# Graph network kernel: mask, maximum and residual of the edge phase on other engines, and a new order of TensorE's work in the layer steps

## The diff under test

In the layer steps, the logits of a beat are issued ahead of the transposes, products and sweep of that beat, and a sweep piece is issued as two halves in different beats. In the edge phase, TensorE no longer adds the penalty; DVE adds it while it takes a chunk to SBUF, without a maximum, and takes the maximum of the row in a pass of its own. POOL, after its product of tile t, adds the bias to the residual tile of t, which DVE did. One DVE operation on one column becomes a tensor_scalar. The stores of the output and the reloads of the residual go from SP's queue to ACT's, so that SP's queue has only the loads of adj.

```diff
@@ -785,13 +785,15 @@
                 nc.tensor.matmul(psL[n % 2][:, 0:w], lhs, kh2[:, cols], start=True, stop=False)
                 nc.tensor.matmul(psL[n % 2][:, 0:w], lhs, kl2[:, cols], start=False, stop=True).then_inc(S["lg_done"], 1)

-            def sweep(i):
+            def sweep(i, half):
                 t, p = divmod(i, NPIECE)
+                middle = (PIECES[p] + PIECES[p + 1]) // 2
+                blocks = range(middle, PIECES[p + 1]) if half else range(PIECES[p], middle)
                 acc = psS[t % 2][:, 0:SN]
                 whole = psS[t % 2][:, 0:SN + SX]
                 if s == 1 and t == 0:
                     pe.wait_ge(S["x2_ready"], p + 1)
-                if p == 0:
+                if p == 0 and half == 0:
                     if t >= 2:
                         pe.wait_ge(S["sa_free"], t - 1)
                     nc.tensor.matmul(whole, ident[:], s_op[:, t, 0:SN + SX], start=True, stop=False)
@@ -802,15 +804,16 @@
                         for k in range(KC):
                             nc.tensor.matmul(acc, xT[:, t % 2, k * P:(k + 1) * P], u12[:, k, :], start=False, stop=False)
                 pe.wait_ge(slab_in[i % NSLAB], 16 * (i // NSLAB + 1))
-                for j in range(PIECES[p], PIECES[p + 1]):
+                for j in blocks:
                     ins = nc.tensor.matmul(acc, slab[:, i % NSLAB, j - PIECES[p], :], s_op[:, j, 0:SN], start=False, stop=(j == NT - 1))
                 if s == 0:
                     pe.wait_ge(strip_in[i % 2], 16 * (i // 2 + 1))
-                    for j in range(PIECES[p], PIECES[p + 1]):
+                    for j in blocks:
                         k = j - PIECES[p]
                         ins = nc.tensor.matmul(psS[t % 2][:, SN + j:SN + j + 1], strip[:, i % 2, k * P:(k + 1) * P], s_op[:, 0, D:SN],
                                                start=False, stop=(j == NT - 1), skip_group_check=True)
-                ins.then_inc(S["slab_used"], 1)
+                if half:
+                    ins.then_inc(S["slab_used"], 1)

             def claim(kind, i):
                 v = PLACE[kind, i]
@@ -887,6 +890,10 @@
                 logits(n)
             for g in range(TRIPLES + 1):
                 for b in range(BEATS):
+                    if g + 1 < TRIPLES:
+                        loads = len(roles(g + 1))
+                        for n in due(b, 34 - 9 * loads, 34, NCH * loads):
+                            logits(3 * NCH * (g + 1) + n)
                     if g >= 1:
                         first = 3 * NGRP * (g - 1)
                         quads = NGRP * len(roles(g - 1))
@@ -905,14 +912,10 @@
                                     mix_attended(t)
                                 if after == 4:
                                     project(t)
-                    if g + 1 < TRIPLES:
-                        loads = len(roles(g + 1))
-                        for n in due(b, 34 - 9 * loads, 34, NCH * loads):
-                            logits(3 * NCH * (g + 1) + n)
                     if g < TRIPLES:
                         first = 12 if s == 1 and g == 0 else 3
-                        for i in due(b, first, BEATS - 1, NPIECE * len(roles(g))):
-                            sweep(3 * NPIECE * g + i)
+                        for i in due(b, first, BEATS - 1, 2 * NPIECE * len(roles(g))):
+                            sweep(3 * NPIECE * g + i // 2, i % 2)


 def flat(ap):
@@ -1156,13 +1159,11 @@
         em = sb("e_rows", [P, 3, NPAD], F32)
         adj = sb("e_adj", [P, 3, NPAD], F32)
         pen = sb("e_pen", [P, 2, NPAD], BF16)
-        identb = sb("e_identb", [P, P], BF16)
         wh = sb("e_wh", [P, 4, CH], F16)
         wl = sb("e_wl", [P, 4, CH], F16)
         xr = sb("e_xr", [P, 2, D], F32)
         bias = sb("e_bias", [P, D], F32)
         o = sb("e_out", [P, 2, D], F32)
-        mx = sb("e_mx", [P, 3, NCH], F32)
         nb, den = (sb("e_" + n, [P, 3], F32) for n in ("nb", "den"))
         fac = sb("e_fac", [P, 2], F32)
         natt = sb("e_natt", [P, NT], F32)
@@ -1170,7 +1171,7 @@
         na = {n: sem("e_node_" + n) for n in ("cut", "top", "all_top", "shift", "exps", "total", "inverse", "done")}
         S = {n: sem("e_" + n) for n in (
             "bias_in", "lg_done", "lg_free", "nb_ready", "exp_done", "w_ready", "tr_done", "hi_done", "lo_done",
-            "ax_done", "fac_ready", "xr_ready", "out_ready", "zero", "identb", "pen_ready")}
+            "ax_done", "fac_ready", "xr_ready", "out_ready", "zero", "pen_ready")}
         adj_in = [sem(f"e_adj_in{i}") for i in range(3)]
         xr_in, stored = ([sem(f"e_{n}{i}") for i in range(2)] for n in ("xr_in", "stored"))
         c.callback(cleared)
@@ -1183,16 +1184,9 @@
                 sp.dma_start(adj[:, t], adjR[t]).then_inc(adj_in[t], 16)
             for t in range(2):
                 sp.dma_start(xr[:, t], x1_d[:, t, :]).then_inc(xr_in[t], 16)
-            for t in range(NT):
-                if t + 3 < NT:
-                    sp.wait_ge(S["w_ready"], t + 1)
-                    sp.dma_start(adj[:, t % 3], adjR[t + 3]).then_inc(adj_in[t % 3], 16)
-                sp.wait_ge(S["out_ready"], t + 1)
-                sp.dma_start(out[:, t, :], o[:, t % 2]).then_inc(stored[t % 2], 16)
-                if t + 2 < NT:
-                    sp.dma_start(xr[:, t % 2], x1_d[:, t + 2, :]).then_inc(xr_in[t % 2], 16)
-            for u in range(2):
-                sp.wait_ge(stored[u], 16 * (NT // 2))
+            for t in range(NT - 3):
+                sp.wait_ge(S["w_ready"], t + 1)
+                sp.dma_start(adj[:, t % 3], adjR[t + 3]).then_inc(adj_in[t % 3], 16)

         @block.gpsimd
         def _(pool):
@@ -1206,6 +1200,10 @@
                 pool.wait_ge(adj_in[t % 3], 16 * (t // 3 + 1))
                 pool.wait_ge(S["exp_done"], t + 1)
                 nc.gpsimd.tensor_tensor(em[:, t % 3], em[:, t % 3], adj[:, t % 3], ALU.mult).then_inc(S["w_ready"], 1)
+                if t == 0:
+                    pool.wait_ge(S["bias_in"], 16)
+                pool.wait_ge(xr_in[t % 2], 16 * (t // 2 + 1))
+                nc.gpsimd.tensor_tensor(xr[:, t % 2], xr[:, t % 2], bias[:], ALU.add).then_inc(S["xr_ready"], 1)

         @block.scalar
         def _(act):
@@ -1216,6 +1214,12 @@

             act.wait_ge(na["shift"], 1)
             nc.scalar.activation(natt[:], natt[:], ACT.Exp, bias=col[:, 2:3], accum_out=col[:, 3:4]).then_inc(na["exps"], 1)
+            def store(t):
+                act.wait_ge(S["out_ready"], t + 1)
+                act.dma_start(out[:, t, :], o[:, t % 2]).then_inc(stored[t % 2], 16)
+                if t + 2 < NT:
+                    act.dma_start(xr[:, t % 2], x1_d[:, t + 2, :]).then_inc(xr_in[t % 2], 16)
+
             act.wait_ge(S["zero"], 1)
             exponent(0)
             for t in range(NT):
@@ -1228,13 +1232,18 @@
                     nc.scalar.activation(wh[:, n % 4, 0:w], psT[n % 4][:, 0:w], ACT.Copy).then_inc(S["hi_done"], 1)
                     if q == 1 and t + 1 < NT:
                         exponent(t + 1)
+                    if q == 4 and t >= 1:
+                        store(t - 1)
+            store(NT - 1)
+            for u in range(2):
+                act.wait_ge(stored[u], 16 * (NT // 2))

         @block.vector
         def _(dve):
             def penalty(t):
                 dve.wait_ge(adj_in[t % 3], 16 * (t // 3 + 1))
                 if t >= 2:
-                    dve.wait_ge(S["lg_done"], NCH * (t - 1))
+                    dve.wait_ge(S["lg_free"], NCH * (t - 1))
                 nc.vector.tensor_scalar(pen[:, t % 2, 0:N], adj[:, t % 3, 0:N], 0.0, NEG_BIG, ALU.is_le, ALU.mult).then_inc(S["pen_ready"], 1)

             def take(t, ch):
@@ -1243,20 +1252,20 @@
                 if ch == 0 and t >= 3:
                     dve.wait_ge(S["tr_done"], NGRP * (t - 2))
                 dve.wait_ge(S["lg_done"], n + 1)
-                nc.vector.tensor_scalar(em[:, t % 3, ch * CH:ch * CH + w], psL[n % 2][:, 0:w], 1.0, None, ALU.mult, ALU.max,
-                                        accum_out=mx[:, t % 3, ch:ch + 1]).then_inc(S["lg_free"], 1)
+                if ch == 0:
+                    dve.wait_ge(S["pen_ready"], t + 1)
+                cols = slice(ch * CH, ch * CH + w)
+                nc.vector.tensor_tensor(em[:, t % 3, cols], psL[n % 2][:, 0:w], pen[:, t % 2, cols], ALU.add).then_inc(S["lg_free"], 1)

             def highest(t):
                 dve.wait_ge(S["lg_free"], NCH * (t + 1))
-                nc.vector.tensor_reduce(nb[:, t % 3:t % 3 + 1], mx[:, t % 3], AX.X, ALU.max, negate=True).then_inc(S["nb_ready"], 1)
+                nc.vector.tensor_reduce(nb[:, t % 3:t % 3 + 1], em[:, t % 3, 0:N], AX.X, ALU.max, negate=True).then_inc(S["nb_ready"], 1)

             def finish(t):
                 u = t % 2
                 nc.vector.reciprocal(fac[:, u:u + 1], den[:, t % 3:t % 3 + 1]).then_inc(S["fac_ready"], 1)
-                dve.wait_ge(xr_in[u], 16 * (t // 2 + 1))
```

(15 more changed lines are left out.)

## The program it belongs to

```python
# first network, twice
logits = Q @ W2 @ K.T                      # 3327 x 3327
keep   = the largest entries of each row until their softmax sums to 0.9
A      = softmax(where(keep, logits, -inf))
Xf = Rf @ Xf;  Xb = Rb @ Xb;  Xa = A @ Xa  # Rf, Rb: adj + I, scaled by row and column sums
Z  = Z + (Xf @ U1[s] + Xb @ U2[s] + Xa @ U3[s])
...
# second network
h = x @ edge_w
e = where(adj > 0, h @ h.T, -9e15)
edge_att = softmax(e, axis=1)
node_att = softmax(x @ node_w, axis=0)
out = x + adj * (node_att * edge_att) @ (x @ weight) + bias
```

## The kernel as it stood

| | |
|---|---|
| time, median of three | 4098.3 us (4093.86 to 4099.82) |
| profiled execution | time 4103.59 us, span 4101.8 us |
| busy over the span | PE 75%, DVE 89%, ACT 73%, POOL 9% |
| first step, 100 to 1550 us | DVE 1441.39 of 1450 us, PE 1084.76 us, granted clock 0.88 |
| second step, 1750 to 3250 us | DVE 1446.52 of 1500 us, PE 1154.41 us, granted clock 0.89 |
| edges, 3500 to 3750 us | PE 221.82 of 250 us, DVE 170.19 us, ACT 69.71 us, POOL 72.25 us, granted clock 0.99 |
| edges, 3500 to 4000 us | 526 of the 676 products of line 1338 (26 per tile); DVE's take of a chunk (line 1246) 650 ns and 83 ns for its accumulator |
| one DVE pass over 3327 fp32 columns with two operands (line 658) | 3682 ns, 684 of them |

### One profiled run, no edit

One profiled execution on the slowest core, in us unless ns is written; L12 is line 12 of the kernel. 1 busy time (PEld: TensorE's weight loads), 2 busy tenths in 40 slices (PEclk: granted clock), 3 DMA queues, 4 the chain that ended last, 5 costly groups with the idle time before them and its releaser, 6 DMA issues. The chain is left out here.

```text
span 4101.8 us, 41817 instructions
## 1 busy us (share of the span) xinstructions
PE 3071.6 (75%) x14330; PEld 2114.4 (52%) x14330; DVE 3651.9 (89%) x4924; ACT 2989.3 (73%) x3969; POOL 360.4 (9%) x430
## 2 busy tenths in 40 slices
PE   5567778787687875288687877968789246988888
PEld 4356656566565664135354443534445244666666
DVE  6999999999999997899999999999989675666666
ACT  6999999999999921799999999999991022222232
POOL 2000000000000000000000000000000063322222
PEclk8689989899898987699898998989899678999999
DMA  2112122221221220311111111111111052122221
GB/s 85 59 51 95 51 70 75 70 83 53 79 75 61 84 69 16 128 55 32 41 43 32 44 34 43 34 39 39 38 45 39 11 176 97 59 82 92 78 78 47
DMA packets 108901, 254.26 MB, mean 62 GB/s; under 512 B 11984, under 2 KB 47888, under 8 KB 105360
## 3 DMA queue, kind: packets, MB, share of 16 engines
q1 hardware_dynamic: 89968, 224.32, 17.0%
q10 hardware_dynamic: 18720, 27.27, 1.8%
HBM read 217.47 MB, written 34.08 MB: 61 GB/s over the span
## 5 line engine op out<-in xcount | busy, mean ns | idle before, releaser
L658 DVE SCALAR_TENSOR_TENSOR s_dump<-s_rows,s_mid 128x3327 bf16<-128x3327 f32 x684 | 2518.2, 3682 | 0.7 <-issue 0.2
L608 ACT ACTIVATE s_adump<-s_rows,s_mid 128x3327 bf16<-128x3327 f32 (+1 forms) x304 | 933.6, 3071 | 9.9
L613 ACT ACTIVATE s_adump<-s_rows,s_mid 128x3327 bf16<-128x3327 f32 (+1 forms) x304 | 930.0, 3059 | 5.6 <-ACT s_xa_out L506 2.8
L806 PE MATMUL bank<-x,s_slab 128*128 128x512 f32 x1352 | 620.3, 612 | 0.0
L849 PE MATMUL bank<-hb,s_wT 128*128 128x256 f32 x1352 | 358.8, 410 | 126.0 <-ACT s_wT L497 126.0
L849 PE MATMUL bank<-xab,s_wT 128*128 128x256 f32 x1352 | 350.5, 404 | 115.7 <-ACT s_wT L497 115.7
L806 PEld LDWEIGHTS bank<-x,s_slab 128*128 128x128 f32 x1352 | 267.4, 198 | 319.4 <-issue 313.3
L1228 ACT ACTIVATE e_wh<-bank 128x512 f16<-128x512 f32 (+1 forms) x182 | 102.4, 565 | 445.8 <-PE bank L1327 445.7
L497 ACT ACTIVATE s_wT<-bank 128x512 f32<-128x512 f32 (+1 forms) x364 | 201.2, 553 | 285.5 <-PE bank L838 285.5
L838 PE MATMUL bank<-ident,s_rows 128*128 128x128 f32 x1352 | 224.6, 292 | 171.6 <-DVE s_rows L678 171.6
L849 PEld LDWEIGHTS bank<-hb,s_wT 128*128 128x128 f32 x1352 | 259.6, 203 | 176.8 <-ACT s_wT L497 82.1
(11 more groups left out here) (171 smaller groups left out, 4646.2 us busy)
## 6 DMA issues: line engine op xcount, KB each, us to landing
s_slab<-adjT_dram SPq DMA_DIRECT2D x104, 448.0 KB, 3.9
e_adj<-adjR_dram SPq DMA_DIRECT2D x26, 1664.0 KB, 7.1
s_slab<-adjT_dram SPq DMA_DIRECT2D x104, 384.0 KB, 3.5
strip<-adjR_dram SPq DMA_DIRECT2D x52, 448.0 KB, 3.5
strip<-adjR_dram SPq DMA_DIRECT2D x52, 384.0 KB, 3.3
su_d<-s_su_out ACTq DMA_DIRECT2D x26, 256.0 KB, 2.1
zu_d<-s_zu_out ACTq DMA_DIRECT2D x26, 256.0 KB, 2.0
sx_d<-s_sx_out ACTq DMA_DIRECT2D x26, 256.0 KB, 2.0
```

The costliest lines, as they stand in the source:

```text
L608: nc.scalar.activation(adump[:], row(g, 2), ACT.Sign, bias=st(mid, g, 2), accum_out=cnt[:]).then_inc(S["a_eval"], 1)
L613: nc.scalar.activation(adump[:], row(g, 2), ACT.Relu, bias=st(mid, g, 2), accum_out=gap[:]).then_inc(S["a_eval"], 1)
L658: nc.vector.scalar_tensor_tensor(out=dump[:], in0=row(g, r), scalar=st(mid, g, r), in1=row(g, r), op0=ALU.is_gt, op1=ALU.mult, accum_out=s ...
L806: ins = nc.tensor.matmul(acc, slab[:, i % NSLAB, j - PIECES[p], :], s_op[:, j, 0:SN], start=False, stop=(j == NT - 1))
```

## Forecast, written ahead of the run

The prediction took TensorE to bound the edge phase and DVE the layer steps. From 4098 us it took 79 us for the edge phase and 30 us for the steps: 3989, say 3990 us, range 3955 to 4035.

## On the chip

New time over old: 0.9682, so faster.

The changed kernel takes 3967.5 us (3966.17 to 3969.12) against 4099.1 us for the kernel before, timed beside it: ratio 0.9682, 95% interval 0.9665 to 0.9699, 131.5 us less. The forecast was 3990 us, 3955 to 4035. An execution now and then is granted a lower clock and takes longer: the times here leave such executions out, and only the waits of one of them (4114.07 us, clock 0.80) are used, in the first experiment.

The account below looks back on a forecast made before the run.

Parts of the forecast that it names:

- TensorE set the pace of the edge phase: Edge phase: 24.7 us per tile, of which TensorE is busy about 21.9.
- TensorE's two waits: Edge phase: the change removes 1.2 us per tile of waits for the penalty and 1.5 us of waits for takes.
- The gross gain of 4.2 us per tile: Edge phase: 1.5 us of penalty products, 1.2 us of penalty waits and 1.5 us of take waits removed per tile.
- the net gain of 3.5 us: Edge phase, per tile: 4.2 us removed, 0.7 us of new wait allowed; 84 us in 24 tiles.
- The new wait of 0.7 us per tile: Edge phase: allowed for DVE's added maximum pass of about 3.5 us directly before the next penalty of 1.9 us.
- The 5 us for a longer filling: Edge phase: 5 us taken off the 84 us gain for a longer filling.
- 79 were forecast: Edge phase: 3.5 us in 24 tiles is 84 us, less 5 us for filling, 79 us saved.
- a forecast of 30: Layer steps: logits first and halved sweeps return some 30 us of DVE's waits for logits, 47.7 and about 7 us.
- The way to the other side: Edge phase: small DVE operations still behind POOL's multiply, takes stall TensorE 5 us or more per tile; 4120 us, slower 0.03.

Follow-up runs that it names:

- the first experiment: Bias addition alone moved from DVE to POOL in the kernel before, with the one-column operation a tensor_scalar: 4014.8 us against 4098.7 us.

## Review

### Why the prediction was right, and where it was off

The main cause of the outcome is the bias addition. On DVE this small operation (128 x 256, two operands in SBUF) could not end before POOL's 7.2 us multiply. Moved alone to POOL in the kernel before (with the one-column operation as a tensor_scalar), it took the time from 4098.7 to 4014.8 us, 84 us of the 131.5; put back alone on DVE it cost the changed kernel 97.6 us. The rest is the mask, 25 us when put back on TensorE, and the layer steps, 29 us. In the changed kernel the stores' new queue is worth nothing (3970.0 us with them back, against 3967.5).

One row of the kernel before shows the contention (line 1257, all 26: shortest, median and longest in ns; first and last start):

```profile
L1257 DVE TENSOR_TENSOR e_xr<-e_xr,e_bias x26: 406/5838/6426, 3508.5 to 4094.2; 128x256 f32<-128x256 f32 x26
```

The same operation takes 406 ns in the last two tiles, when POOL has finished, and 5838 ns in the median. In one turn of the kernel before it started 1.7 us into POOL's multiply and ended 0.3 us after it (3809.38 against 3809.11 us). The longest, 6426 ns, started earlier in the multiply and also ended 0.3 us after it. The split, with one operand in a bank and one in SBUF, and in the changed kernel the takes with the mask, of the same kind, ran beside the same multiply at 0.68 us. The Trainium skill, page "SBUF — State Buffer", sections "SBUF: two separate sides" and "Who interferes with whom", says that DVE and GpSimd share a pair of ports under an exclusive lock, that a DVE operation with two SBUF inputs contends with a GpSimd operation that reads SBUF, and that the second to start blocks fully. The trace agrees: 5838 ns beside the multiply against 406 ns without it.

Point by point:

- The prediction had TensorE set the pace of the edge phase. That holds for the kernel after (products busy 248.9 of 250 us), not for the kernel before (221.8 of 250 us). There a closed chain set the turn of 24.1 us: the late addition, the output, its store, the load of adj behind the store (7.0 us), the penalty (1.9 us), the scores, the exponential, and POOL's multiply, with which the next addition ends. With the addition on POOL this chain is broken and TensorE's own work is the longest. The sum came out well all the same, because TensorE's waits per turn (2.7 us) are what the chain was longer than its work.
- That TensorE's two waits (25.1 us for the penalty and 31.1 us for takes, in 500 us) both go was right. The prediction gave them two causes, the queue and the late takes; the runs show one. With only the addition moved and the stores still ahead of the loads of adj in one queue, TensorE had neither wait. The output was late, so the store was late, and the load behind it; with an early output the same queue does no harm. Whether the new queue alone would have helped the kernel before was not tried.
- The gross gain of 4.2 us per tile and the net gain of 3.5 us were too small. The turn went from 24.58 to 20.03 us, 4.55 us net of the new wait. From turns of before at the full clock level (24.23 us on average) it is 4.20 us. The other 0.35 us, some 8 us in 24 turns, is a term that the sum lacked: the clock, which fell in four of 22 turns. Two windows of before, a usual turn and a long one (granted clock third from the end):

```profile
3680.00:3704.00 24.00, 21.11 (x152) 14.96 (x151) 16.81 (x27) 6.48 (x10) 7.22 (x1) 1.00 0.24 83
3850.00:3877.00 27.00, 23.21 (x155) 15.81 (x154) 16.89 (x27) 6.95 (x10) 7.23 (x2) 0.94 0.21 73
```

  The turn that starts at 3850.03 lasted 26.96 us. Not all of its excess is the clock: its load of adj took 8.25 us, where 7.0 us is usual, and TensorE's busy time rose by 1.6 us (23.17 against 21.53 us). With the addition put back into the changed kernel the clock cost 1.7 us in 18 of 22 turns, which is why that run lost 97.6 us where the waits alone would explain some 60 (2.5 us in 24 turns).
- The new wait of 0.7 us per tile, put down for the maximum pass next to the penalty, was sized too large: it is 0.3 us at most (4.1 us in 250 us). The pass itself lasts 3.62 us, as estimated (3.5). It is followed by the penalty, the split and the take, 6.6 us from the pass's start to the take's end, and TensorE has nearly that much other work queued. That is about 9 us of the forecast's error.
- The 5 us for a longer filling did not come: from the first instruction of the phase to the first output operation it took 68.1 us before and 66.6 us after. Before, TensorE waited 14.3 us for the first penalty ahead of any scores; now it makes the first two chunks of scores in that time and then waits 9.7 us for the first take.
- In all, the edge phase gave 106.2 us where 79 were forecast.
- The layer steps were sized right, 29.4 us for a forecast of 30, told as the joint effect of order and halves. With whole pieces and the new order the kernel took 3994.2 us, 26.7 us of the 29.4 back. So the length of a piece in front of a chunk of logits is the larger part of what DVE waited for. Halves in the old order were not tried. About 28 us of such waits are still there.
- The way to the other side, DVE's small operations still behind POOL's multiply, did not happen: the one-column operation on DVE is a tensor_scalar with 0.21 us in the middle of the multiply. Whether its old form, with two operands in SBUF, would have been held up there was not tried.

The parts add up: 84 for the addition, 25 for the mask and 29 for the steps are 138 us, and 131.5 us were measured. The difference is of the size of the intervals (0.2%, 7 us). But the parts depend on each other. With the addition left on DVE all the others together brought only 33.6 us (4098.7 to 4065.1), hardly more than the steps alone: the mask is worth its 25 us only once the addition is out of the way.

### What to carry to other kernels

Look for short operations with long durations in a column of means: a 128 x 256 addition of 5.8 us held up two other engines and a transfer, and moving it was worth more than the other parts together. Follow the chain that ended last round one whole turn before calling the busiest engine the one that sets the pace. When an engine waits a little in each turn, read the granted clock of those turns too, since a wait of 2.3 us cost up to 1.7 us more in pace. Where a busy engine serves another through two buffers, cutting its long pieces of other work into halves can be worth more than changing their order: here 26.7 us against 2.7 us, the halves with the new order in place.

### What the runs showed of the hardware

- With the bias addition back on DVE in the changed kernel, a wait of TensorE of 2.29 us in an otherwise full turn is followed by a stretch at the lower clock level (pairs of products 0.82 to 0.86 us apart where 0.43 us is usual), in 18 of 22 turns. After the same wait the other four keep the full level. In the kernel before, the clock fell in four of 22 turns, those whose longest wait was 2.0 to 2.3 us. In the kernel after, with waits of 0.3 us, the granted clock is 1.00 in 3650 to 3900 us. What decides which turns are spared was not tried.
- The maximum over 3327 fp32 columns takes DVE 3.62 us, nearly the 3.68 us of a pass with two operands, where the penalty's one-operand pass with bf16 output takes 1.89 us.
- POOL needs 0.73 us for the addition that takes DVE 0.41 us alone: the slower engine is the right place here, since POOL's own multiply is what holds DVE up.
